# Splitting the experts' weights into bf16 halves during the attention stage of a vision transformer tower

## The edit

During turn m of the cross-head attention one piece is handled: its load is issued at the start of turn m for use in turn m + 1; ScalarE copies piece m - 1 to its high half at the end of u = 1, VectorE subtracts at the end of u = 2, and the sync engine stores both halves to DRAM. There are 17 pieces: two for each of eight experts, and the output weights. The routing stage loads the halves with 18 plain loads; its splitting work on ScalarE, GpSimd and VectorE is gone, and its ring of buffers.

```diff
@@ -959,6 +959,14 @@
     QKV = 3 * HEADS1 * DK1
     OC = HEADS1 * DK1 // P
     VR = 8
+    PIECES, PCOLS = 2 * EXPERTS + 1, DIM // P * 2 * FF // 2
+    w_parts = nc.dram_tensor("expert_weights", (2, EXPERTS + 1, P, 2 * PCOLS), BF16, kind="Internal").ap()
+    S["w_parts"] = w_parts
+
+    def piece(n):
+
+        return A["wo2"] if n == 2 * EXPERTS else A["we"][:, n // 2, n % 2 * PCOLS:(n % 2 + 1) * PCOLS]
+
     value_rows = nc.dram_tensor("value_rows", (TOKENS * HEADS1, DK1), F32, kind="Internal").ap()
     with ExitStack() as c:
         def sb(name, shape, dt=F32):
@@ -971,6 +979,9 @@
         qkv = [sb(f"qkv{par}", [P, 2, GROUPS, HEADS1 * 4]) for par in range(2)]
         v_tok = sb("v_tok", [P, 2, HEADS1 * DK1])
         v_in = sb("v_in", [P, 2, 16, DK1])
+        ew_f = [sb(f"ew_f{u}", [P, PCOLS]) for u in range(2)]
+        ew_hi = [sb(f"ew_hi{u}", [P, PCOLS], BF16) for u in range(2)]
+        ew_lo = [sb(f"ew_lo{u}", [P, PCOLS], BF16) for u in range(2)]
         w_hi, w_lo = sb("wqkv1_hi", [P, DC * QKV], BF16), sb("wqkv1_lo", [P, DC * QKV], BF16)
         wp_hi, wp_lo = sb("wp1_hi", [P, OC * DIM], BF16), sb("wp1_lo", [P, OC * DIM], BF16)
         stage = qkv[1][:, :, :, :].rearrange("p x g n -> p (x g n)")
...
@@ -1084,14 +1095,30 @@
                                  value_rows[first_row:first_row + P * HEADS1, :].rearrange("(c p) d -> p c d", p=P)
                                  ).then_inc(s[f"v_in{jj}"], 16)
 
+                def load_piece(n):
+                    if on(n, PIECES):
+                        wait(sp, s["ew_lo"], n - 1)
+                        sp.dma_start(ew_f[n % 2][:, :], piece(n)).then_inc(s[f"ew_in{n % 2}"], 16)
+
+                def store_piece(n):
+                    if on(n, PIECES):
+                        sp.wait_ge(s["ew_lo"], n + 1)
+                        for part, x in ((0, ew_hi), (1, ew_lo)):
+                            sp.dma_start(w_parts[part, n // 2, :, n % 2 * PCOLS:(n % 2 + 1) * PCOLS], x[n % 2][:, :]
+                                         ).then_inc(s[f"ew_out{n % 2}"], 16)
+
                 for m in range(M + 2):
+                    load_piece(m)
                     store(2 * m - 3)
+                    store_piece(m - 1)
                     if m < M:
                         values(m, 0)
                         values(m, 1)
                     store(2 * m - 2)
 
                 sp.wait_ge(s["h_out"], 16 * TILES)
+                for u in range(2):
+                    sp.wait_ge(s[f"ew_out{u}"], 32 * ((PIECES + 1 - u) // 2))
                 sp.wait_ge(s["gate_in"], 16 * len(S["gate_consts"]))
 
             def slot_index(m, u):
@@ -1183,6 +1210,11 @@
                             evacuate(m, par, 3 * u + 2)
                         if u == 1 and on(m + 1, M):
                             transposed(m + 1, 1 - par)
+                        if u == 1 and on(m - 1, PIECES):
+                            n = m - 1
+                            act.wait_ge(s[f"ew_in{n % 2}"], 16 * (n // 2 + 1))
+                            wait(act, s[f"ew_out{n % 2}"], 32 * (n // 2))
+                            nc.scalar.copy(ew_hi[n % 2][:, :], ew_f[n % 2][:, :]).then_inc(s["ew_hi"], 1)
 
                 high(0)
                 transposed(0, 0)
@@ -1318,6 +1350,11 @@
                             wait(dve, s["a1_rstd"], 2 * j + 2)
                             nc.vector.tensor_scalar(h[:, j, :], h[:, j, :], mv[:, 0:1], rstd[:, 0:1],
                                                     ALU.subtract, ALU.mult).then_inc(s["a1_norm"], 1)
+                        if u == 2 and on(m - 1, PIECES):
+                            n = m - 1
+                            dve.wait_ge(s["ew_hi"], n + 1)
+                            nc.vector.tensor_tensor(ew_lo[n % 2][:, :], ew_f[n % 2][:, :], ew_hi[n % 2][:, :],
+                                                    ALU.subtract).then_inc(s["ew_lo"], 1)
 
                 low(0)
                 transposed(0, 0)
...
@@ -1523,37 +1549,20 @@
 
                 @block.sync
                 def _(sp):
-                    for e in range(PIECES):
-                        if e >= RING:
-                            old = e - RING
-                            if old in BY_DVE:
-                                sp.wait_ge(s["e_w_lo_dve"], old - BY_DVE.start + 1)
-                            else:
-                                sp.wait_ge(s["e_w_lo"], old + 1)
-                        if e >= 2:
-                            sp.wait_ge(s[f"e_w_in{e % 2}"], 16 * (e // 2))
-                        sp.dma_start(stage[:, e % RING, :], piece(A["we"], e)).then_inc(s[f"e_w_in{e % 2}"], 16)
-
-                    sp.dma_start(bias[:, :], A["be"]).then_inc(s["e_bias"], 16)
-                    sp.wait_ge(s["e_bias"], 16)
+                    for e in range(E):
+                        for part, x in ((0, w_hi), (1, w_lo)):
+                            sp.dma_start(x[:, e, :], S["w_parts"][part, e]).then_inc(s["e_w_in"], 16)
+                    for part, x in ((0, wo_hi), (1, wo_lo)):
+                        sp.dma_start(x[:, :], S["w_parts"][part, E, :, 0:FC * DIM]).then_inc(s["e_w_in"], 16)
+                    sp.dma_start(bias[:, :], A["be"]).then_inc(s["e_w_in"], 16)
+                    sp.dma_start(bo[:, :], A["bo"]).then_inc(s["e_w_in"], 16)
+                    sp.wait_ge(s["e_w_in"], 16 * (2 * E + 4))
 
                 @block.scalar
                 def _(act):
-                    act.dma_start(wo_f[:, :], A["wo2"]).then_inc(s["e_consts"], 16)
-                    act.dma_start(bo[:, :], A["bo"]).then_inc(s["e_consts"], 16)
-
-                    def high(e):
-                        act.wait_ge(s[f"e_w_in{e % 2}"], 16 * (e // 2 + 1))
-                        nc.scalar.copy(piece(w_hi, e), stage[:, e % RING, :]).then_inc(s["e_w_hi"], 1)
-
+                    nc.scalar.copy(lower[:, :], lower_f[:, :]).then_inc(s["g_lower"], 1)
                     act.wait_ge(s["g_chain"], 2)
                     nc.scalar.activation(big["p"][:, :, :], big["d"][:, :, :], ACT.Exp).then_inc(s["g_exp"], 1)
-                    high(0)
-                    act.wait_ge(s["e_consts"], 32)
-                    nc.scalar.copy(lower[:, :], lower_f[:, :])
-                    nc.scalar.copy(wo_hi[:, :], wo_f[:, :]).then_inc(s["e_wo_hi"], 1)
-                    for e in range(1, BY_DVE.stop):
-                        high(e)
 
                     K = SLOT_TILES
                     for ch in range(2):
@@ -1561,20 +1570,10 @@
                         act.wait_ge(s["g_hi_high"], ch + 1)
                         nc.scalar.activation(hi1[ch][:, :, K:2 * K], hi1[ch][:, :, K:2 * K], ACT.Copy,
                                              scale=row[:, 0:1]).then_inc(s["g_hi_rest"], 1)
-                    for e in BY_POOL_LATE:
-                        high(e)
 
                 @block.gpsimd
                 def _(pool):
                     nc.gpsimd.memset(ones[:, :], 1.0).then_inc(s["g_pool"], 1)
-
-                    def low(e):
-                        pool.wait_ge(s["e_w_hi"], e + 1)
-                        nc.gpsimd.tensor_tensor(piece(w_lo, e), stage[:, e % RING, :], piece(w_hi, e),
-                                                ALU.subtract).then_inc(s["e_w_lo"], 1)
-
-                    for e in BY_POOL:
-                        low(e)
 
                     K = SLOT_TILES
                     for ch in range(2):
@@ -1582,17 +1581,13 @@
                         nc.gpsimd.tensor_tensor(hi1[ch][:, :, 0:K], hi1[ch][:, :, K:2 * K],
                                                 tnum[:, ch, :].unsqueeze(2).to_broadcast([P, N, K]),
                                                 ALU.mult).then_inc(s["g_hi_high"], 1)
-                    for e in BY_POOL_LATE:
-                        low(e)
-                    pool.wait_ge(s["e_wo_hi"], 1)
-                    nc.gpsimd.tensor_tensor(wo_lo[:, :], wo_f[:, :], wo_hi[:, :], ALU.subtract)
 
                 @block.tensor
                 def _(pe):
 
                     pe.wait_ge(s["g_pool"], 1)
 
-                    pe.wait_ge(s["e_wo_hi"], 1)
+                    pe.wait_ge(s["g_lower"], 1)
                     pe.wait_ge(s["g_count"], 1)
                     a = assigned[:, :, :].rearrange("p t e -> p (t e)")
                     nc.tensor.matmul(ps_pre[:, :], lower[:, :], a, start=True, stop=True)
@@ -1710,11 +1705,6 @@
                                                 count[:, :].unsqueeze(1).to_broadcast([P, N, P]),
                                                 col[f"lo{ch}"][:, :].unsqueeze(2).to_broadcast([P, N, P]),
                                                 ALU.is_equal).then_inc(s["g_lo1"], 1)
-                    for e in BY_DVE:
-                        dve.wait_ge(s["e_w_hi"], e + 1)
-                        nc.vector.tensor_tensor(piece(w_lo, e), stage[:, e % RING, :], piece(w_hi, e),
-                                                ALU.subtract).then_inc(s["e_w_lo_dve"], 1)
-
```

(8 more changed lines are left out.)

## The program it belongs to

```python
gate_logits = jnp.einsum('btd,ed->bte', x, Wg)
gate_scores = jax.nn.softmax(gate_logits, axis=-1)
topk_val, topk_idx = jax.lax.top_k(gate_scores, 2)
topk_val = topk_val / (topk_val.sum(axis=-1, keepdims=True) + 1e-9)
comb = (jax.nn.one_hot(topk_idx, E) * topk_val[..., None]).sum(axis=-2)
for e in range(E):                                   # E = 8
    h = jnp.einsum('btd,hd->bth', x, W1[e]) + b1[e]  # W1: 8 x 1024 x 256
    a, b = jnp.split(h, 2, axis=-1)
    g = a * jax.nn.sigmoid(b)
    out = out + (jnp.einsum('bth,dh->btd', g, Wo) + bo) * comb[..., e:e + 1]
h = layernorm(h + out)
```

## Baseline

| | us |
|---|---|
| median of 3 runs | 1524.44 |
| the profiled execution: its time | 1523.52 |
| its span in the trace | 1521.7 |
| TensorE / VectorE / ScalarE / GpSimd busy in the span | 1252.7 / 1043.9 / 784.0 / 521.3 |
| 620 to 1040 us, cross-head attention: TensorE / VectorE / ScalarE busy | 415.65 / 303.75 / 224.82 |
| 1097 to 1160 us, most of routing: TensorE / VectorE / ScalarE / GpSimd busy | 7.51 / 50.55 / 18.78 / 30.89 |
| routing's first VectorE operation starts | 1108.03 |
| one high half of 128x1024 on ScalarE (mean) | 1.04 |
| one low half of 128x1024 on GpSimd (mean) | 2.19 |
| the four low halves on VectorE, together, from 1164.06 on | 8.46 |
| routing's first five loads, 2.6 MB: issued at; last of them landed at | 1107.99; 1119.4 |
| biases' load of 4096 KB, from issue to landing | 15.1 |

### Its profile

One profiled execution on the slowest core, in us unless ns is written; L12 is line 12 of the kernel. 1 busy time (PEld: TensorE's weight loads), 2 busy tenths in 40 slices (PEclk: granted clock), 3 DMA queues, 4 the chain that ended last, 5 costly groups with the idle time before them and its releaser, 6 DMA issues. The chain is left out here.

```text
span 1521.7 us, 38355 instructions
## 1 busy us (share of the span) xinstructions
PE 1252.7 (82%) x13770; PEld 907.9 (60%) x13825; DVE 1043.9 (69%) x2141; ACT 784.0 (52%) x1486; POOL 521.3 (34%) x623
## 2 busy tenths in 40 slices
PE   5799999995856569999999999999601799999576
PEld 3577777773233448788888887877501344444354
DVE  4888888885988637766777777667488244444587
ACT  3355555553955435555555555555232466665355
POOL 2233333332545201212121212121155466666223
PEclk9899999996965689999999999999855799999899
DMA  7020200000000552233332222333062333334674
GB/s 299 2 85 2 85 3 2 2 2 1 0 0 0 169 116 64 64 78 78 78 81 64 64 68 64 75 80 79 25 213 94 121 132 135 128 131 131 202 220 145
DMA packets 168785, 128.64 MB, mean 85 GB/s; under 512 B 139072, under 2 KB 148416, under 8 KB 167488
## 3 DMA queue, kind: packets, MB, share of 16 engines
q1 hardware_dynamic: 158128, 96.67, 22.9%
q0 software_dynamic: 9216, 28.32, 5.5%
q10 hardware_dynamic: 1296, 1.64, 0.3%
HBM read 82.56 MB, written 44.04 MB: 83 GB/s over the span
## 5 line engine op out<-in xcount | busy, mean ns | idle before, releaser
L1210 POOL TENSOR_TENSOR normed<-probs,inv 128x512 f32<-128x512 f32 x64 | 66.7, 1042 | 429.3 <-DVE inv L1294 429.3
L1309 DVE TENSOR_TENSOR oT_lo<-ps_o,oT_hi 64x256 bf16<-64x256 f32 x256 | 108.1, 422 | 96.2 <-ACT oT_hi L1180 93.7
L85 PE MATMUL ps_p<-h1T_hi,wqkv_hi 128*128 128x256 bf16 x512 | 142.1, 278 | 7.9 <-DVE h1T_lo L1239 6.4
L86 PE MATMUL ps_p<-h1T_lo,wqkv_hi 128*128 128x256 bf16 x512 | 141.3, 276 | 0.0
L87 PE MATMUL ps_p<-h1T_hi,wqkv_lo 128*128 128x256 bf16 x512 | 141.3, 276 | 0.0
L1135 ACT COPY qkv<-ps_p 64x512 f32<-64x512 f32 x128 | 73.5, 575 | 103.5 <-PE ps_p L87 102.9
L1811 ACT COPY ps_eu<-bias_e 128x1024 f32 x72 | 73.1, 1017 | 92.9 <-DVE g L1848 81.0
L1887 PE MATMUL ps_eu<-we_hi,xT_hi 128*128 x288 | 110.5, 384 | 6.3 <-issue 2.5
L1180 ACT CAST oT_hi<-ps_o 64x256 bf16<-64x256 f32 x256 | 93.6, 366 | 38.0 <-PE ps_o L1428 35.7
L1887 PE MATMUL ps_eu<-we_hi,xT_lo 128*128 x286 | 109.4, 382 | 0.8
L1887 PE MATMUL ps_eu<-we_lo,xT_hi 128*128 x272 | 104.1, 383 | 0.0
(11 more groups left out here) (290 smaller groups left out, 3759.6 us busy)
## 6 DMA issues: line engine op xcount, KB each, us to landing
value_rows<-v_tok SPq DMA_DIRECT2D x128, 128.0 KB, 2.4
v_in<-value_rows SPq DMA_DIRECT2D x32, 512.0 KB, 4.2
pair_g<-gated_rows SPq DMA_DIRECT2D x32, 512.0 KB, 4.0
patches<-patches_in SPq DMA_DIRECT2D x3, 3072.0 KB, 10.4
stage_we<-we_in SPq DMA_DIRECT2D x16, 512.0 KB, 4.5
qkv<-fold_in SPq DMA_DIRECT2D x2, 2048.0 KB, 18.2
h_rows<-h SPq DMA_DIRECT2D x32, 128.0 KB, 1.7
bias_e<-be_in SPq DMA_DIRECT2D x1, 4096.0 KB, 15.1
```

What stands on the lines that cost most here:

```text
L85: nc.tensor.matmul(out, sh, mh, start=first and k == 0, stop=False)
L86: nc.tensor.matmul(out, sh, ml, start=False, stop=False)
L1309: ins = nc.vector.tensor_tensor(lo[q, pp], src[64 * pp:64 * pp + 64, ip], hi[q, pp], ALU.subtract)
```

## On the chip

| | before | after |
|---|---|---|
| median, us | 1523.47 (1522.03 to 1525.01, 4 runs) | 1501.51 (1498.66 to 1503.72, 4 runs) |
| profiled execution's time / its span, us | 1523.52 / 1521.7 | 1498.66 / 1496.9 |
| routing's first VectorE operation | 1108.03 | 1109.13 |
| routing's last VectorE operation | 1176.82 | 1160.63 |
| slot tiles' first VectorE operation | 1186.15 | 1161.13 |

A forecast was written before the change was run, and what follows sets the result against it. Routing was taken to bound the stretch, through the biases' late load and VectorE operations stalled beside GpSimd's subtractions. The terms summed as 1524.4 - 24.7 + 2 = 1501.7 us; predicted 1501.5, range 1495 to 1511.

The forecast's parts named there:

- The stalls in VectorE's chain: Routing: small VectorE operations held beside GpSimd's subtractions, about 17 us over ten operations; chain from 69 to 51 us.
- the part near the end: Near the end of routing's VectorE chain: one more stall, of 1 us, removed.
- The end of routing: Biases' load landing at 1185.8 held the slot tiles to 1186.15; without that wait they start near 1161.5.
- The loads: Routing: 12.9 MB only stream in beside the chain, 47 to 49 us, just hidden behind 51.
- The 275: Loads' rate in GB/s, from 2.6 MB landing 11.4 us after issue, 9.5 without some 2 of latency.
- The range's upper end: 1511 us, for routing's loads at nearer 220 GB/s, which then are the longer path.
- The added work: Attention: 17 ScalarE copies of 1.04 us and 17 VectorE subtractions of about 1.1 us land in gaps behind TensorE.
- the steady tiles: Attention's steady macro tiles: 1 us counted for the added copies and subtractions.
- the drain: Attention's drain, where nothing hides behind TensorE: 1 us counted for the added work.
- the last stores: The last piece's halves, stored after the last normalisation, hold the new stage back by about 1.7 us.
- the rival of 1536 us: Attention: gaps don't hide the work, TensorE waits each time, all 36.4 us exposed; slower given 0.04.
- The sum: Whole kernel: 1524.4 - 24.7 + 2 = 1501.7 us, the gain of 24.7 coming from slot tiles starting earlier.

The follow-up runs named there:

- the memsets: Changed kernel with ten GpSimd memsets of 128x2048 on an unused tile in routing, where the run before had subtractions: 1509.35 us in one execution.
- the added half alone: Changed kernel's attention stage with its splitting and stores, but the routing stage of the kernel before, stored halves never read: 1527.17 us against 1523.92.

## Review

### Why the prediction was right

The time forecast was 1501.5 us, the median measured 1501.51. The main cause: with the experts' weights split in the attention stage, GpSimd no longer subtracts beside and behind the routing stage's VectorE chain. In the kernel before, VectorE's operations with two tensor inputs, and also its copies and operations with a constant within on-chip memory, were held until the subtraction beside them ended. Without that the chain is 17.3 us shorter. Behind the chain 8.8 us more are gone, in which GpSimd's last subtractions and then the biases' load ended. The changed kernel with ten such subtractions put back on unused tiles took 1516.58 us, 15.1 more than the changed kernel. Point by point:

- **The stalls in VectorE's chain, forecast 17 + 1 us, the chain to fall from 69 to 51.** It fell from 69.0 to 51.7 us; the ten stalled operations up to the end of the running sums gave 16.8, the part near the end 0.5 and not 1. The two operations that compute the tokens' shares (128x32) went from 3.7 to 0.42 us together. Of the 16.8 us, operations with two tensor inputs had 8.9, copies 6.0 and one operation with a constant 1.9, so nearly half of the gain is of a second kind. The Trainium skill (SBUF — State Buffer, Who interferes with whom) has VectorE and GpSimd share a port pair that one instruction holds to its end: a VectorE instruction with two inputs in on-chip memory contends with a GpSimd instruction that reads there, not with one that only writes. These runs agree: beside subtractions two-input operations took 1.77 to 2.23 us, beside memsets of about the same length 0.42. Beside the memsets it was copies (up to 1.85 us) and one operation with a constant (0.82) that were held, which a write is enough for; the ten subtractions put back held two-input operations alone.
- **The end of routing, forecast to follow the chain and no longer the biases' load.** Right. 9.1 us lay between VectorE's last index and the next stage, now 0.3. With that load alone issued early, the kernel before took 1519.74 instead of 1523.92 us, and GpSimd's last subtraction became what ended the stage. So the load had 4.4 of the 9.1 us, and GpSimd's late subtractions 4.3, a second cause of the late end behind the first.
- **The loads, forecast at 275 GB/s and 47 to 49 us, just hidden.** This term was mis-sized, without effect on the sum. They moved 413 GB/s over 30 us, and the biases, all but the last of them, landed 34 us after routing's start, 17.6 us before the chain ended and not 2 to 4. The 275 took 2.6 MB to be issued at once at 1107.99. But a load of the old ring waits until the one two before it has landed, so the ring's third and fourth were issued only at 1113.2 and 1115.0, and the rate read was that of a few loads under way. The same trace had a better row: while the biases' load ran by itself, from 1176.5 to 1184.5 us, 365 GB/s came in. (The 12.9 MB are 12,928 KB over a thousand; in the bytes that the rates count they are 13.2.) The range's upper end, for slower loads, falls with this reading. The Trainium skill (SBUF — State Buffer, A bandwidth-pool intuition that's wrong) puts the path from off-chip memory to a core at about 358 GB/s and that of DMA to on-chip memory at 436. With one core at work the trace is above the first and below the second, and the measurement decides.
- **The added work, forecast to vanish in gaps of TensorE's making: 1 us for the steady tiles, 1 for the drain, 1.7 for the last stores.** That the gaps take it in was right, but 3.7 us were forecast and the trace has 2.0, and in other places. The two gaps looked at, where VectorE and ScalarE wait for TensorE, were 2.30 and 1.76 us and are 1.05 and 0.81, with a subtraction of 1.23 us (not 1.1) and a copy of 1.05 ahead of them. Fourteen steady macro tiles cost 0.04 us together. 0.9 us are lost earlier, at the attention's start, where the first values come back later; the first piece's load runs beside them there, a likely cause that no run isolates. The drain, forecast at 1, cost nothing: by VectorE's last operation the lag is down to 0.4. The wait for the last stores is 1.6 (0.30 before, 1.92 now). With the added half alone the kernel took 1527.17 us against 1523.92, 2 to 5 us more, so 2.0 may be the low end of the price, and the rival of 1536 us, with all the work exposed, is out.
- **The sum.** By stages the trace gives 26.1 - 2.0 = 24.1 us, where the forecast had 26.4 - 3.7 = 22.7; the medians give 22.0. The forecast's own terms, 18 for the chain and 8.8 for the wait behind it, make 26.8, so it wrote down 0.4 less than they give. That the median fell within 0.01 us of the forecast is luck: the gain was missed by 0.3 us and the price by 1.7, the profiled executions and the medians differ by 2, and the changed kernel's four runs spread over 5.

### What to carry to other kernels

Look for VectorE operations whose mean is a multiple of what their size asks for, and see what GpSimd does beside them: work on GpSimd beside a chain of small dependent VectorE operations isn't free, though nobody waits for its result. Work that can be done ahead belongs in a stage bound by another engine, at a place where the two engines that do it already wait for that one; the waits in the timeline give the room, and here waits of 2.30 and 1.76 us took in work of 1.23 and 1.05, at 0.04 us for fourteen macro tiles. Such work's first load is better not issued where the stage's start already waits for DMA: the 0.9 us lost here lay there. And after the last useful operation of a stage, look at what lands or ends last, and at what ends just ahead of it: the biases' load, issued behind a ring that waits for computing, took 15.1 us and cost 4.4, because GpSimd's subtractions would have ended the stage 4.3 us late without it. Before a rate is read off loads, see whether they were issued together.

### What the runs showed of the hardware

- Beside GpSimd subtractions (ten of 2.12 to 2.18 us in 22.43 us) VectorE's two-input operations were held in turn, one per GpSimd instruction, while its reductions with one input kept their 0.42 us. One operation with a constant, issued within 0.1 us of a subtraction's start, took its 0.18; others beside subtractions took 1.2 to 2.1.
- Beside GpSimd memsets the picture turned over: two-input operations free (0.42 us), copies of 16 to 128 columns took 1.82 to 1.85 us, one operation with a constant 0.82. A copy out of TensorE's accumulator (0.42) and the reductions (0.42) were not held.
- With nothing else to do, 13.2 MB in 20 loads came in at 413 GB/s over 30 us, at a DMA share of 1.03, where loads through a ring of four buffers, each issued when the one two before it had landed, had been read as 275.
- GpSimd's product of 128x2304 takes 8.16 us where it starts 0.15 us behind a VectorE comparison of 4.4 us, and 8.08 and 8.09 us where it starts 0.23 behind; its end is 8.3 us behind the comparison's start each time. So the comparison seems to set its end. If the product waits the whole comparison out, it takes 3.9 us itself, less than the 4.8 that the subtractions' 2.12 us for 1024 columns would give. VectorE's next comparison, 2.56 us when nothing holds it, takes 6.40 beside the product and ends 2.4 us behind it. No run took the two apart, so this is still open.
